# Another order of work on every engine, and the attention product in 32-row tiles

## The chip, the cores and the metric

One core of a Trainium2 chip. The metric is the device time of one execution in microseconds (us), the median of several runs. Its five engines run their own queues in order and meet at semaphores: TensorE (PE) does matmuls into the eight banks of PSUM, VectorE (DVE), ScalarE (ACT) and GpSimd (POOL) do the rest, SyncE (SP) issues transfers.

## The reference, cut to what matters

128 sequences of 32 tokens with 128 features first pass a small mixture of experts, then six layers of which each is a local attention and a gated feed-forward block:

```python
for i in range(DEPTH):                                   # 6
    x = attn_layer(shift_tokens(x), Wqkv[i], q_scale[i], k_scale[i], Wo[i]) + x
    x = ffn_layer(shift_tokens(x), ln_g[i], ln_b[i], W1[i], b1[i], W2[i], b2[i]) + x

# attn_layer: 16 heads of 64; q, k, v = split(x @ Wqkv)
q = l2norm(q) * qs;  k = l2norm(k) * ksc                 # then rotary, scaled by position
sim = einsum(q, k) * 8;  causal mask;  attn = softmax(sim)
out = einsum(attn, v) @ Wo
# ffn_layer
hg = layernorm(x) @ W1 + b1;  a, gate = split(hg);  return a * gelu(gate) @ W2 + b2
```

A sequence is as long as the attention window, so each sequence attends within itself.

## The kernel before, in words

After the experts the activations `x` stay on chip, features on partitions. Tokens are cut in tiles of 128 (four sequences), four tiles make a group of 512, eight groups make the batch. One **turn** works on one group; there are 48 of them (6 layers of 8 groups) in a loop, and one of each at the ends written out. A turn has four **tiles**, j = 0 to 3, and each engine has its own list of what it does in a tile (`turn` under each engine). Tile j projects q, k and v of token tile n, and, in a software pipeline, transposes and scores the tile before it (n-1), and multiplies probabilities with values, projects out and adds the result for the one before that (n-2). In j = 2 and 3 of each turn lies also the feed-forward block of the group before: mean, variance and deviation in j = 2, the two matmul layers in j = 3.

In one tile the work flows so:

- PE `project`: six chunks c of 512 columns (0, 1 are q; 2, 3 k; 4, 5 v), three matmuls each (L712 to L714), into the four banks of `a_ring`. ACT squares a chunk (`square`, L876), DVE multiplies it with the rotary tables (`rotary`, L1120: two instructions), which frees the bank. v chunks are copied out by ACT (`values`, L893).
- DVE sums the squares for the norms (`sum_squares`, L1127; `guard_sums`, L1134), ACT takes logarithm and exponential of them (`guess_norms`), POOL refines (`refine_norms`, L1032 to L1038). POOL adds the swapped rotary half (`swapped_add`, L1056) and multiplies q and then k by the norms (L1079), which raises `q_ready` and `k_ready`.
- PE `transpose_qk` (L727): four steps f of four 128x128 transposes, f = 0, 1 for q and 2, 3 for k, into the two banks of `x_ring`; ACT copies each out (`take_qkT`, L904). PE `score`: the mask (L738), then 64 small products with 64 rows and 32 columns (L747), into two banks of their own. DVE subtracts the maximum (L1141, L1143), ACT exponentiates, DVE sums and inverts (L1149, L1151), POOL multiplies by the inverse (L1086), DVE transposes blocks of 32x32 (`transpose_p`, L1109).
- ACT writes these blocks on the diagonal of `bd` in four copies (`block_diagonal`, L886), so that `attend` (L765) needs one 128-row matmul for each of 16 heads: 128x64 weights, 128 columns. ACT copies the result to `oT` in two halves (`take_oT`, L942), PE multiplies it with Wo (`project_out`, L781), DVE adds it to `x` (`add_attention`, L1160).

A float32 matmul shows in the trace as two records, each with its own weight load. The order is written out by hand in the `turn` functions; PE alternates one chunk of `project` with one step of `transpose_qk`, then does `score`, `attend` and `project_out`.

## Time and profile before

| | |
|---|---|
| median of 3 runs | 3508.35 us (3506.55 to 3508.96) |
| profiled execution | 3504.34 us, its span 3502.2 us |
| mean granted clock of TensorE | 0.979 |
| PE busy | 3037.6 us, 87% |
| PE weight loads | 2390.4 us, 68% |
| DVE busy | 2560.8 us, 73% |
| ACT busy | 2472.7 us, 71% |
| POOL busy | 2373.9 us, 68% |

The shares are averages over the whole span, in which the experts take the first 320 us or so. Matmuls are pipelined, so their durations overlap; what one costs the queue is read from start to start.

### The profile page before, as it was taken

The numbers are of one execution on the slowest core, as the hardware profiler recorded it, in microseconds if no ns is written. First come the engines' busy times: TensorE is split into PE (matmuls) and PEld (weight loads), VectorE is DVE, ScalarE is ACT, GpSimd is POOL, SyncE is SP. The second block draws the span as 40 slices with busy tenths as digits, with TensorE's granted clock in tenths as the row PEclk, the third lists the DMA queues.
The fourth block names the chain that finished last, engine by engine and source line by source line (L and its number), as shares of the span: only waits on it lengthen the run. The fifth ranks groups of instructions, "written<-read, shape, count | busy, mean of one in ns | idle before, by whom it ended". The sixth has DMA issues, their size and how long they took to land. (4 is left out here: it accounts for less than half of the span.)

```text
span 3502.2 us, 111426 instructions
## 1 busy us (share of the span) xinstructions
PE 3037.6 (87%) x43488; PEld 2390.4 (68%) x43488; DVE 2560.8 (73%) x4192; ACT 2472.7 (71%) x4683; POOL 2373.9 (68%) x2486
## 2 busy tenths in 40 slices
PE   8999688888888888888888888888888888888885
PEld 6777576666666666667666667666667676666664
DVE  6666677777777777777778777778777777777774
ACT  4444577777777777777777777777777777777774
POOL 2222676776776777777777767777777777777672
PEclk9999899999999999999999999999999999999998
DMA  3000000000000000000000000000000000000000
GB/s 107 0 0 0 24 1 2 1 1 2 31 1 2 1 1 1 31 1 1 1 1 1 31 1 1 2 1 7 26 1 1 2 1 7 4 1 1 2 1 25
DMA packets 8836, 28.23 MB, mean 8 GB/s; under 512 B 1310, under 2 KB 3100, under 8 KB 7708
## 3 DMA queue, kind: packets, MB, share of 16 engines
q1 hardware_dynamic: 8172, 24.23, 2.0%
q8 instruction: 224, 3.67, 0.4%
q10 hardware_dynamic: 432, 0.26, 0.0%
q14 instruction: 8, 0.07, 0.0%
HBM read 22.39 MB, written 2.10 MB: 7 GB/s over the span
## 5 line engine op out<-in xcount | busy, mean ns | idle before, releaser
L1056 POOL TENSOR_TENSOR rcos<-rcos,rsin 128x512 f32<-128x512 f32 x768 | 968.0, 1283 | 417.1 <-DVE rsin L1120 417.1
L876 ACT ACTIVATE sq<-psum 128x512 f32<-128x512 f32 x768 | 463.3, 603 | 471.0 <-PE psum L714 454.9
L1079 POOL TENSOR_TENSOR rcos<-rcos,rn 128x1024 f32<-128x1024 f32 x384 | 727.1, 1915 | 15.0
L1120 DVE TENSOR_TENSOR rcos<-psum,tab 128x512 f32<-128x512 f32 x768 | 525.2, 684 | 210.7 <-ACT sq L876 199.7
L727 PE MATMUL psum<-ident_sb,rcos 128*128 128x128 f32 x3072 | 476.8, 278 | 166.1 <-ACT qT L904 95.2
L727 PEld LDWEIGHTS psum<-ident_sb,rcos 128*128 128x128 f32 x3072 | 369.6, 141 | 329.2 <-POOL rcos L1079 121.1
L712 PE MATMUL psum<-wqkv_hi,xs_hi 128*128 128x512 f32 x1152 | 541.6, 470 | 38.2 <-issue 28.6
L1120 DVE TENSOR_TENSOR rsin<-psum,tab 128x512 f32<-128x512 f32 x768 | 521.5, 679 | 0.0
L765 PE MATMUL psum<-bd,v_sb 128*64 128x128 f32 x6144 | 394.0, 282 | 143.0 <-ACT bd L886 142.2
L886 ACT COPY bd<-pT 32x512 f32<-32x512 f32 x768 | 470.8, 613 | 13.0 <-DVE pT L1109 5.7
L714 PE MATMUL psum<-wqkv_hi,xs_lo 128*128 128x512 f32 x1152 | 465.6, 404 | 0.0
L713 PE MATMUL psum<-wqkv_lo,xs_hi 128*128 128x512 f32 x1152 | 460.9, 400 | 0.0
L1127 DVE TENSOR_REDUCE ss<-sq 128x16 f32<-128x1024 f32 x384 | 457.6, 1192 | 0.0
L765 PEld LDWEIGHTS psum<-bd,v_sb 128*64 128x64 f32 x6144 | 344.2, 140 | 163.3 <-ACT bd L886 157.9
L781 PEld LDWEIGHTS psum<-oT,wout_sb 128*128 128x128 f32 x3072 | 361.0, 191 | 121.3 <-ACT oT L942 98.8
L781 PE MATMUL psum<-oT,wout_sb 128*128 128x128 f32 x3072 | 383.5, 278 | 48.9 <-ACT oT L942 48.9
L1160 DVE TENSOR_TENSOR x<-psum,x 64x128 f32 (+1 forms) x384 | 110.9, 289 | 361.0 <-PE psum L781 358.1
L904 ACT COPY kT<-psum 128x512 f32<-128x512 f32 x384 | 220.8, 590 | 74.9 <-PE psum L727 74.8
L904 ACT COPY qT<-psum 128x512 f32<-128x512 f32 x384 | 225.4, 587 | 54.1 <-PE psum L727 54.1
L712 PEld LDWEIGHTS psum<-wqkv_hi,xs_hi 128*128 128x128 f32 x1152 | 223.3, 194 | 52.0 <-issue 42.9
L747 PEld LDWEIGHTS psum<-kT,qT 64*32 64x32 f32 x24576 | 226.2, 105 | 47.1 <-issue 46.8
L447 ACT ACTIVATE hid_hi<-psum 128x512 fp32r<-128x512 f32 x224 | 134.2, 599 | 173.7 <-PE psum L361 171.5
(120 smaller groups left out, 5415.0 us busy)
## 6 DMA issues: line engine op xcount, KB each, us to landing
wqkv_sb<-wqkv_dram SPq DMA_DIRECT2D x6, 1536.0 KB, 7.3
wout_sb<-wout_dram SPq DMA_DIRECT2D x6, 512.0 KB, 3.9
out_dram<-xin SPq DMA_DIRECT2D x8, 256.0 KB, 2.0
w_sb<-w_dram SPq DMA_DIRECT2D x6, 341.0 KB, 7.6
xin<-xT_in_dram SPq DMA_DIRECT2D x1, 1792.0 KB, 9.5
w_raw<-wi_dram SPq DMA_DIRECT2D x5, 256.0 KB, 2.7
w_raw<-wo_dram SPq DMA_DIRECT2D x5, 256.0 KB, 2.9
w_sb<-w_dram SPq DMA_DIRECT2D x6, 128.0 KB
```

The source lines that it names most:

```text
L712: nc.tensor.matmul(psum[:, b, :], xs_hi[:, j % 2, :], wqkv_hi[:, w], start=True, stop=False)
L713: nc.tensor.matmul(psum[:, b, :], xs_hi[:, j % 2, :], wqkv_lo[:, w], start=False, stop=False)
L714: nc.tensor.matmul(psum[:, b, :], xs_lo[:, j % 2, :], wqkv_hi[:, w], start=False, stop=True).then_inc(a_full[b], 1)
L727: last = nc.tensor.transpose(psum[:, X0 + b, i * P:(i + 1) * P], rcos[:, (j - 1) % 2, f, i * P:(i + 1) * P], ident_sb[:, :])
L765: last = nc.tensor.matmul(psum[64 * odd:64 * odd + 64, X0 + b, i * P:(i + 1) * P], v_sb[:, (j - 2) % 4, hh * HD:(hh + 1) * HD], bd[:, HP * ...
L781: last = nc.tensor.matmul(psum[:, X0 + b, 0:TILE], wout_sb[:, hp, :], oT[:, hp, :], start=hp == 0, stop=hp == HP - 1)
L876: nc.scalar.activation(sq[:, c, :], psum[:, b, :], ACT.Square).then_inc(sq_done, 1)
L886: last = nc.scalar.copy(bd[t, :, t], pT[t, :, :])
L1056: last = nc.gpsimd.tensor_tensor(c[:, :, own], c[:, :, own], s[:, :, other], ALU.add)
L1079: nc.gpsimd.tensor_tensor(t, t, rn[:, j % 2, HEADS * qk:HEADS * (qk + 1)].unsqueeze(2).to_broadcast([P, HEADS, HD]), ALU.mult).then_inc(re ...
L1120: last = nc.vector.tensor_tensor(dst.rearrange("p (h e) -> p h e", e=HD), src, tab[:, t:t + 1, :].to_broadcast([P, 8, HD]), ALU.mult)
L1127: return nc.vector.tensor_reduce(ss[:, j % 2, HEADS * qk:HEADS * (qk + 1), 0], sq[:, 2 * qk:2 * qk + 2, :].rearrange("p c (h e) -> p (c h) ...
```

## The change

- **PE.** The four chunks of q and k are projected in one run. Then come transposes f = 0, 1, chunk 4, transposes f = 2, the first half of `attend`, transposes f = 3, the second half of `attend`, chunk 5, in j = 3 the first feed-forward layer, then `score`, `project_out`, and in j = 3 the second feed-forward layer (before, it came ahead of `project_out`). `mean_x` goes behind chunk 4, `mean_square` ahead of `score`.
- **attend** uses the transposed probabilities `pT` directly, without `bd`: for each half f, each pair of heads, each of two sequences and each head of the pair one matmul of 32 rows, 64 weight columns and 32 columns, 64 of them in a tile where there were 16. The result goes into the two banks of `score`, not into `x_ring`; so `score` waits until `oT` is copied. `oT` is copied by one ACT instruction of 1024 elements a partition.
- **ACT.** `block_diagonal` is gone. Squares of chunks 0 to 2 come first; copies out of PSUM (q, k, `oT`, v) all stand ahead of `guess_norms`. `normalized` stands first in j = 3.
- **POOL.** The probabilities are multiplied by their inverse sums after q and before k is multiplied by its norms; `divide_deviation` comes ahead of `refine_norms`, `normalized_low` first in j = 3.
- **DVE.** Both `sum_squares` come after all four `rotary`; `transpose_p` has the same place in j = 3 as in the others; `add_attention` in j = 3 comes ahead of the feed-forward sum.

```diff
                 def attend(it, j, f):
                     m = it * GT + j - 2
-                    pe.wait_ge(bd_done, known(m + 1))
-                    for f in range(2):
...
+                    if f == 0:
+                        pe.wait_ge(pT_done, known(m + 1))
+                        pe.wait_ge(s_done, known(m + 1))
                         pe.wait_ge(const_loaded, 80)
-                        for i in range(4):
+                    else:
+                        pe.wait_ge(av_full, known(m * 4 + 2))
+
+                    for hp in range(HP):
+                        for o in range(2):
+                            t = slice(SEQ * (2 * f + o), SEQ * (2 * f + o + 1))
                             for odd in range(2):
-                                hh = 2 * (4 * f + i) + odd
+                                hh = 2 * hp + odd
+                                at = f * HP * SEQ + SEQ * hp
                                 last = nc.tensor.matmul(
-                                    psum[64 * odd:64 * odd + 64, X0 + b, i * P:(i + 1) * P],
-                                    v_sb[:, (j - 2) % 4, hh * HD:(hh + 1) * HD], bd[:, HP * odd + 4 * f + i, :],
+                                    psum[64 * odd:64 * odd + 64, S0 + o, at:at + SEQ],
+                                    v_sb[t, (j - 2) % 4, hh * HD:(hh + 1) * HD], pT[t, HP * odd + hp, :],
                                     start=True, stop=True)
...
                 def score(it, j):
                     pe.wait_ge(s_done, known(m))
+                    pe.wait_ge(oT_done, known(m))
...
             # PE
                 def turn(it):
...
+                        if front:
+                            for c in range(4):
                                 project(it, j, c)
+                        if cd:
+                            transpose_qk(it, j, 0)
+                            transpose_qk(it, j, 1)
+                        if front:
+                            project(it, j, 4)
+                        if mid:
                             mean_x(it)
+                        if cd:
+                            transpose_qk(it, j, 2)
+                        if ef:
+                            attend(it, j, 0)
+                        if cd:
+                            transpose_qk(it, j, 3)
+                        if ef:
+                            attend(it, j, 1)
+                        if front:
+                            project(it, j, 5)
+                        if mid:
+                            mean_square(it)
+                        if last:
                             ffn_up(it, j)
+                        if cd:
                             score(it, j)
+                        if ef:
+                            project_out(it, j)
+                        if last:
                             ffn_down(it, j)
...
             # ACT
+                def take_oT(it, j):
+                    m = it * GT + j - 2
+                    act.wait_ge(av_full, known(m * 4 + 4))
+                    nc.scalar.copy(oT[:, :, :].rearrange("p h (f o t) -> p o f h t", o=2, t=SEQ),
+                                   psum[:, S0:S0 + 2, :].rearrange("p o (f h t) -> p o f h t", f=2, t=SEQ)
+                                   ).then_inc(oT_done, 1)
...
             # POOL
                             refine_norms(it, j)
                             pool.wait_ge(rn_done, known(n + 1))
+                            pool.wait_ge(qadd_done, known(n + 1))
+                            multiply_norms(j, 0).then_inc(q_ready, 1)
                         if has_cd(it, j):
                             pool.wait_ge(rinv_done, known(n))
                             nc.gpsimd.tensor_tensor(p_sb[:, :, :], p_sb[:, :, :],
...
+                        if front:
+                            pool.wait_ge(kadd_done, known(n + 1))
+                            multiply_norms(j, 1).then_inc(k_ready, 1)
...
             # DVE
+                        if front:
                             rotary(it, j, 0)
                             rotary(it, j, 1)
+                        if ef:
                             transpose_p(it, j)
+                        if mid:
+                            centre(it)
+                        if front:
                             rotary(it, j, 2)
                             rotary(it, j, 3)
+                            sum_squares(j, 0)
                             sum_squares(j, 1).then_inc(dve_norm, 1)
                             guard_sums(it, j)
+                        if last:
+                            gate(it, j)
+                        if cd:
                             subtract_max(it, j)
...
+                        if ef:
                             add_attention(it, j)
+                        if cd:
                             sum_exp(it, j)
+                        if last:
+                            add_ffn(it, j)
```

## Rows read from the trace of the kernel before

**Rows 1.** Stages by time: length, busy us per engine (instructions), granted clock, DMA; tiles 1, 3.

```profile
1010.32:1023.58 13.26, 11.61 (x212) 9.60 (x212) 10.85 (x19) 10.06 (x21) 11.11 (x13) 1.00 0.00 0
...
1037.63:1062.47 24.84, 20.38 (x238) 15.28 (x239) 15.62 (x26) 15.93 (x28) 16.60 (x16) 0.93 0.01 2
```

**Rows 2.** The line L924, once a turn: durations, first and last start.

```profile
L924 ACT ACTIVATE xn<-xg,lp x48: 813/815/817, 462.2 to 3473.8; 128x512 f32<-128x512 f32 x48
```

**Rows 3.** PE in order of time in tile 1: start, length, line, idle before and releaser.

```profile
1014.23 0.60 PE L727 MATMUL psum<-ident_sb,rcos 128*128 128x128 f32 x4
1014.59 0.48 PE L712 MATMUL psum<-wqkv_hi,xs_hi 128*128 128x512 f32 x1
...
1016.07 0.39 PE L738 MATMUL psum<-mask_bf,ident_bf 128*128 128x256 bf16 x2
1016.39 1.29 PE L747 MATMUL psum<-kT,qT 64*32 64x32 f32 x128
1018.38 1.97 PE L765 MATMUL psum<-bd,v_sb 128*64 128x128 f32 x32 [0.70 <-ACT bd L886]
1020.81 2.02 PE L781 MATMUL psum<-oT,wout_sb 128*128 128x128 f32 x16 [0.47 <-ACT oT L942]
1022.59 0.49 PE L712 MATMUL psum<-wqkv_hi,xs_hi 128*128 128x512 f32 x1
...
1024.08 0.66 PE L727 MATMUL psum<-ident_sb,rcos 128*128 128x128 f32 x4 [0.54 <-POOL rcos L1079]
```

**Rows 4.** POOL in order of time, the same tile.

```profile
1018.34 2.51 POOL L1056 TENSOR_TENSOR rcos<-rcos,rsin 128x512 f32<-128x512 f32 x2 [1.59 <-DVE rsin L1120]
...
1022.12 3.77 POOL L1079 TENSOR_TENSOR rcos<-rcos,rn 128x1024 f32<-128x1024 f32 x2
1025.85 1.05 POOL L1086 TENSOR_TENSOR p_sb<-p_sb,rinv 128x512 f32<-128x512 f32 x1
```

**Rows 5.** DVE in order of time, the same tile.

```profile
1019.49 0.68 DVE L1141 TENSOR_REDUCE mx<-psum 128x16 f32<-128x512 f32 x1
...
1023.09 0.59 DVE L1160 TENSOR_TENSOR x<-psum,x 64x128 f32 x2 [2.19 <-PE psum L781]
1023.71 0.69 DVE L1149 TENSOR_REDUCE sums<-p_sb 128x16 f32<-128x512 f32 x1
...
1024.71 0.69 DVE L1120 TENSOR_TENSOR rcos<-psum,tab 128x512 f32<-128x512 f32 x1
```

**Rows 6.** ACT in order of time, the same tile.

```profile
1015.84 2.48 ACT L886 COPY bd<-pT 32x512 f32<-32x512 f32 x4
...
1020.10 1.05 ACT L942 COPY oT<-psum 128x512 f32<-128x512 f32 x2
```

**Rows 7.** PE in order of time, tile 2 (first row) and tile 3.

```profile
1033.98 1.10 PE L801 MATMUL psum<-xsq,mean_w 128*128 128x512 f32 x2 [0.29 <-ACT oT L942]
...
1043.31 0.66 PE L727 MATMUL psum<-ident_sb,rcos 128*128 128x128 f32 x4 [2.01 <-ACT qT L904]
...
1048.15 0.39 PE L812 MATMUL psum<-xn_hi,w_hi 128*85 128x512 f32 x1
...
1050.93 0.39 PE L738 MATMUL psum<-mask_bf,ident_bf 128*128 128x256 bf16 x2
...
1055.75 2.85 PE L827 MATMUL psum<-h,w_sb 128*128 128x512 f32 x6
...
1061.48 0.49 PE L712 MATMUL psum<-wqkv_hi,xs_hi 128*128 128x512 f32 x1 [1.10 <-issue]
```

**Rows 8.** ACT and POOL in order of time, tile 3.

```profile
1040.82 0.81 ACT L924 ACTIVATE xn<-xg,lp 128x512 f32<-128x512 f32 x1 [1.87 <-POOL xg L1042]
...
1054.48 0.24 POOL L1032 TENSOR_TENSOR nt_a<-y 128x32 f32<-128x32 f32 x1 [4.18 <-ACT y L935]
```

**Rows 9.** Weight loads grouped by line: busy us, mean ns of one, idle before, releasers.

```profile
L765 PEld LDWEIGHTS psum<-bd,v_sb 128*64 128x64 f32 x6144 | 344.2, 140 | 163.3 <-ACT bd L886 157.9 <-issue 3.3
...
L747 PEld LDWEIGHTS psum<-kT,qT 64*32 64x32 f32 x24576 | 226.2, 105 | 47.1 <-issue 46.8
```

251 lines of the change are left out of this document (105 added, 146 removed).

## The prediction, made before the change was run

> **What bounds the kernel now.** The order of reading was: the busy shares and slices of the page, the stages of one turn by time, the recurring line that gives the turn, then each engine's timeline through one tile, and the longest waits. The page shows no full engine and an even picture over 48 turns, so the question is what one turn waits for. The line that makes `xn` runs once a turn, 48 times [rows 2]: (3473.8 - 462.2) / 47 = 64.1 us a turn. The reader is to see in the stages that tile 1 takes 13.26 us and tile 3 24.84 us (23.35 in the next turn), and that in tile 1 PE is busy for 11.61, POOL 11.11, DVE 10.85, ACT 10.06 [rows 1]: none is full, all are near. So the bound is a chain that goes round through several engines, with PE as the fullest link.
>
> PE's timeline shows the gaps [rows 3]. `attend` waits 0.70 for the four `bd` copies of ACT, `project_out` 0.47 for `oT`, the next transposes 0.54 for POOL's product with the norms. On the others: POOL waits 1.59 for `rotary` of k, because DVE sums squares of q ahead of it [rows 4]; DVE waits 2.19 for `project_out` [rows 5]. In tile 3 it is worse: PE stands 2.01 behind ACT [rows 7], where ACT stood 1.87 before `xn` with the copy of `qT` queued behind it, and POOL stands 4.18 before it can refine the norms, since guess_norms on ACT comes behind gelus, a table load and `bd` [rows 8]. The clock granted in tile 3 is 0.93 of full [rows 1].
>
> **PE's own work, in us of its queue, start to start.** A chunk of `project`: from chunk 4 to the mask are two chunks, 1.48, so 0.74, six are 4.44 [rows 3]. Four transposes are 0.36, a tile has four such steps, 1.44. Mask 0.32 and scores 1.22 (1.29 with the end of the last): 1.54. `project_out`: 1.78 to the next chunk. `attend` before: 1.97. Sum before: 11.17, and 13.26 with the waits.
>
> **The new `attend`.** It has 64 matmuls, so 128 records of 32 rows, 64 weight columns, 32 moving columns. No row shows this form. Nearest from below: the scores, also 128 records with 32 moving columns, take 1.22, that is 9.5 ns each [rows 3]; there eight tiles of the array take turns, here four in each half. From the other side: the old form, 61 ns a record (1.97 / 32), two tiles taking turns [rows 3]; 128 of these would be 7.9. What sets the cost is probably the weights. Loads take 105 ns for 32 columns and 140 for 64 [rows 9]; 35 ns more for 32 more columns is about 1.1 ns a column at most, some 50 ns for 64, and over four tiles 13 ns. I take 15, near the scores' row since the shape is nearest to it: 1.9 for both halves, against 1.97. So the matmuls save nothing. They bring changes of shape between transposes and attend. Between mask and scores 0.1 of the 0.32 is not streaming (the two mask matmuls start 0.11 apart), so I take 0.1 for each of three such changes on the path, bounds 0 and 0.3. `attend` costs 2.2; PE's own tile is 11.4, nothing gained. The Trainium skill, TensorE: Matmul & The Clock Gate, section "Wait — 56ns, not 53.3ns?", says that matmuls never start closer than about 25 ns, however small. By that rule alone the 128 would be an estimated 3.2; the 9.5 ns of the scores speak against it here. What such a price would do is the second case below.
>
> **The edits, with what they remove.** The four `bd` copies cost ACT 2.48 a tile [rows 6] and PE the 0.70 wait. ACT keeps one copy to `oT` of 1024 elements; I take the 1.05 of the two halves [rows 6] (bounds 1.0 and 1.3: it writes in pieces of 32). ACT falls to about 7.6 of a tile and is never last. Its order (PSUM copies first) lets guess_norms follow the sums by 0.6. DVE's own work stays 10.85; `rotary` of k comes about 1.1 earlier, which takes away the 1.59 wait of POOL, and the sums of squares fall where POOL is busy with swapped adds. POOL's own work stays 11.11. Projecting q and k in one run costs nothing: banks 0 to 3 are free by then, and the transposes that had to wait for `q_ready` now have 2.2 us of chunks ahead of them, so the 0.54 wait goes. Nothing is added to SP, and no transfer moves. The memset of `bd` goes, once.
>
> **What is late next.** POOL now multiplies k by its norms behind the probabilities, and PE's `score` waits for the copy of `oT`, since both use the same banks. That closes a loop, which I follow from one `k_ready` to the next (rows 3 to 6, handoffs of 0.05 included): transposes f = 2, 0.41; first half of attend 1.05; transposes f = 3, 0.46; second half with its end 1.20; `oT` 1.10; mask and scores 1.60; from the start of `project_out` to the add on DVE 2.28 (1020.81 to 1023.09); add 0.62; sums and inverse 1.00; probabilities 1.05; k product 1.92 (3.77 for two). Sum 12.7 us. The queue behind each waiting instruction is in the loop or has slack: chunk 5 hides 0.74 of the `oT` copy, and PE stands 0.5 before `score`. POOL needs 11.1 of the 12.7, DVE 10.9.
>
> **The turn.** PE's view gives each tile as own work, plus 0.5 before `score`, plus the wait for `k_ready`. From the end of `project_out` to the next `k_ready` are 0.5 + 0.62 + 1.00 + 1.05 + 1.92 = 5.1, and PE has 4.4 ahead of it (four chunks, two steps of transposes, chunk 4).
> - Tile 1: 11.4 + 0.5 + 0.7 = 12.6, by the loop 12.7.
> - Tile 0: POOL has caught up by then, since the second feed-forward layer (2.68 of PE) lies between: 12.0.
> - Tile 2: mean and variance add 0.86 and 0.93 (two matmuls as in the first of rows 7), which cover both waits: 13.3.
> - Tile 3: 11.4, the first layer of 18 matmuls at 0.232 (twelve in 2.78, rows 7) 4.2, the second 2.7, `score` waits for nothing; 1.2 for `k_ready`, as POOL has `xg` to divide; 0.4 for the bank of chunk 5; half of the 1.10 that PE stands at the loop's end in this turn and not in the next [rows 7]: 20.5.
>
> Sum 58.5, against 64.1: 5.6 a turn. Most comes from tile 3 (24.1 in the mean of both turns, less 20.5), where the two waits and the late norms go. Over 47 turns 263 us. The first and last turns, written out, and the experts stay as they are; I put nothing for them. From the profiled execution's 3504.3 us (its span 3502.2 and 2.1 around it) this leaves 3241. It stood 4 us below the median of the runs, so about 3240 stands for both.
>
> **The rivals.**
> 1. The forecast, 3240, with its own range of 3130 to 3340: the lower end is `attend` at the scores' 9.5 ns and no cost for changing shape (1 us less in four tiles, 188 tiles: 3053 at the very least, if POOL didn't hold the tile above 11.7), the upper one a half-clock stretch that stays. Chance 0.70.
> 2. The small matmuls overlap only two deep: 50 ns of weights over two tiles, 25 ns a record, 3.2 for `attend`. The loop and PE's own work grow by 1.3 a tile, 188 tiles, 244 us: 3485. For it: weights of 64 columns take two of four column strips, so at most two matmuls differ in columns. Against it: the scores, where more than four records run at a time. The rule quoted above would end at the same place. Chance 0.10.
> 3. Slower: the same place at a higher price, 32-row tiles that don't load beside each other at all. `attend` lies twice on the loop and has no cover. The point from which it decides is a pair of halves of 1.9 + 5.6 / 4 = 3.3 us, 26 ns a record; at 50 ns (6.4) it is 4.5 more in 188 tiles, some 4090. Chance 0.09, the near edge of it far more than that end.
> 4. The order helps less than the loop says: the clock. In tile 3 PE still stands 1.2 and 0.5; if the granted clock falls there each turn as before (0.93 over 24.84 is 1.7 us), while PE is now nearly full, 1.7 in 47 turns, and waits of 0.3 in each tile that I missed, 56 us: 3380. For it: the rows of tile 3; against it: before, a 2.01 stall led to it. Chance 0.11.
> That the order isn't what the words say can be excluded: each queue follows its list.
>
> **How the numbers follow.** A measurement of this kernel can tell about 0.2%, 7 us. Range 3110 to 3470: it takes in the forecast, the fourth case and the near side of the second. Faster 0.88 (cases 1, 4 and most of 2), same 0.03, slower 0.09.
>
> **What would show it.** In the profile after: `attend` at 1.9 for 128 records of PE in two bursts (over 3.3 and the forecast falls); no wait for `bd`; POOL waiting under 0.5 for `rsin` and for `y`; tile 1 at 12.7, tile 3 at 20.5; PE waiting before transposes f = 2 for POOL's second product, and before the mask for `oT`. If tile 1 has shrunk by more than 1 us, `attend` or the `oT` copy is cheaper than I took it; if tile 3 hasn't shrunk by 3, its stalls were not what I named.

## The result and the profile after

The changed kernel takes 3428.93 us (median of 4 runs, 3425.47 to 3437.39) beside 3508.65 us of the kernel before (3506.55 to 3518.72) on the same chip: a ratio of 0.9771, with a 95% interval of 0.9745 to 0.9797. It is faster, by 80 us; the forecast was 268. The profiled execution took 3430.78 us, its span 3429.0, and the granted clock is 0.979 on the mean, as before.

From the page of the changed kernel: the busy time of each engine with the number of its instructions, and the queue that brings instructions to the core (packets, MB, share of 16 engines):

```profile
PE 3166.3 (92%) x61920; PEld 2480.7 (72%) x61920; DVE 2566.3 (75%) x4192; ACT 2045.1 (60%) x3723; POOL 2352.1 (69%) x2485
...
q8 instruction: 575, 9.42, 1.2%
```

PE went from 87% to 92%, ACT from 71% to 60% without the copies to `bd`; POOL and DVE do what they did. The second line had no part in the prediction. On the page of the kernel before it reads:

```profile
q8 instruction: 224, 3.67, 0.4%
```

The line that runs once a turn, in the changed kernel (instructions, ns, first and last start), answers to [rows 2]:

```profile
L927 ACT ACTIVATE xn<-xg,lp x48: 797/800/813, 455.6 to 3401.5; 128x512 f32<-128x512 f32 x48
```

(3401.5 - 455.6) / 47 = 62.7 us a turn, where it was 64.1: 1.4 less, 66 us in all; another 7 us came ahead of the first turn of the loop. The forecast had 58.5. One turn of the changed kernel by stages, tiles 2, 3, 0 and 1 (columns as in [rows 1]: stretch, length, busy time with count of PE, PE's weight loads, DVE, ACT and POOL, granted clock, DMA):

```profile
1005.21:1019.73 14.52, 13.98 (x316) 10.97 (x314) 11.56 (x19) 10.70 (x21) 10.87 (x14) 1.00 0.01 2
1019.73:1040.22 20.49, 19.32 (x334) 14.16 (x333) 15.12 (x26) 13.09 (x22) 15.53 (x16) 1.00 0.01 3
1040.22:1053.76 13.54, 12.28 (x308) 10.19 (x309) 10.20 (x16) 7.79 (x15) 9.92 (x11) 1.00 0.02 4
1053.76:1067.62 13.86, 12.40 (x311) 10.12 (x310) 10.84 (x18) 7.50 (x15) 10.96 (x12) 1.00 0.02 4
```

Tile 3 is what was forecast, 20.49. Its clock is 1.00 in this turn, 0.93 in the turn of [rows 1]. Tiles 0, 1 and 2 are longer than forecast, and tiles 0 and 1 longer than before. With the start of each tile's first chunk taken from the trace in turns 1 to 46 of the loop, the medians, and the mean of the whole turn, are:

| us | tile 0 | tile 1 | tile 2 | tile 3 | mean turn |
|---|---|---|---|---|---|
| before | 12.60 | 13.23 | 14.07 | 24.21 | 64.39 |
| forecast | 12.0 | 12.7 | 13.3 | 20.5 | 58.5 |
| changed | 13.64 | 13.85 | 14.17 | 20.43 | 62.98 |

So all of the gain is in tile 3, 3.8 us, and 1.8 of it are given back in the other three. PE's timeline through tiles 0 and 1 of the changed kernel (start, length, line, shapes, count, and in brackets the idle time before and what ended it) answers to [rows 3]:

```profile
1049.43 0.38 PE L738 MATMUL psum<-mask_bf,ident_bf 128*128 128x256 bf16 x2 [0.56 <-ACT oT L944]
1049.74 1.29 PE L747 MATMUL psum<-kT,qT 64*32 64x32 f32 x128
1051.02 1.46 PE L783 MATMUL psum<-oT,wout_sb 128*128 128x128 f32 x11
1053.18 0.82 PE L783 MATMUL psum<-oT,wout_sb 128*128 128x128 f32 x5 [0.70 <-issue]
...
1058.90 0.66 PE L726 MATMUL psum<-ident_sb,rcos 128*128 128x128 f32 x4 [0.55 <-POOL rcos L1072]
1059.49 1.13 PE L768 MATMUL psum<-pT,v_sb 32*64 32x32 f32 x64
1060.55 0.66 PE L726 MATMUL psum<-ident_sb,rcos 128*128 128x128 f32 x4
1061.14 1.13 PE L768 MATMUL psum<-pT,v_sb 32*64 32x32 f32 x64
1062.20 0.50 PE L711 MATMUL psum<-wqkv_hi,xs_hi 128*128 128x512 f32 x1
...
1063.58 0.39 PE L738 MATMUL psum<-mask_bf,ident_bf 128*128 128x256 bf16 x2 [0.41 <-issue]
1063.90 0.89 PE L747 MATMUL psum<-kT,qT 64*32 64x32 f32 x81
1065.28 0.61 PE L747 MATMUL psum<-kT,qT 64*32 64x32 f32 x47 [0.49 <-issue]
1065.81 2.05 PE L783 MATMUL psum<-oT,wout_sb 128*128 128x128 f32 x16
```

Three things are to be seen. Half of `attend` takes 1.06 from its start to the next line's (1059.49 to 1060.55), which is what the forecast had put. The four transposes beside it take 0.59 where 0.36 had been read between chunks. And two runs of matmuls that wait for nothing are torn: `project_out` stops after 11 of its 16 records, the scores after 81 of their 128, with "issue" in the bracket, time in which the engine waited for no other.

These stops are regular. Numbering the records of each such run in each turn and listing every gap over 0.23 us between two neighbours gives, for the changed kernel: tile 0, `project_out`, after record 11, in 47 of 47 turns, 1.02 from start to start on the mean; tile 1, scores, after record 81, 36 times, 0.57; tile 2, `project_out`, after record 15, 34 times, 0.56. With a dozen others the gaps add up to 91.7 us. In the kernel before they add up to 8.7, and the largest kind among them comes 4 times. A stop at the same matmul in each turn, while semaphores are raised at times that vary, speaks of the instruction stream and not of data. The starts and ends of the single instruction packets say the same: the stop of tile 0 above, from 1052.21 to 1053.18, ends 1.34 behind the landing of a packet that was under way from 1050.88 to 1051.84. How general that is stands behind the experiments.

The waits of the changed kernel (who, for whom, total us, times, longest):

```profile
POOL p_sb L1099 <- DVE rinv L1166: 296.6, 154, 12.0
...
POOL nt_a L1043 <- ACT y L938: 233.7, 144, 5.6
...
POOL rcos L1067 <- DVE rsin L1135: 84.5, 130, 1.4
...
PE psum L726 <- POOL rcos L1072: 62.7, 100, 4.1
...
PE psum L783 <- issue: 46.9, 79, 2.1
...
PE psum L738 <- ACT oT L944: 27.3, 46, 0.7
...
PE psum L768 <- DVE pT L1124: 3.6, 1, 3.6
```

The mask (L738) waits some 0.6 for `oT` in tile 0 and 0.4 in tile 1, where the same wait is put down to "issue"; before transposes f = 2 PE waits for POOL's second product, 0.55 in tile 1 and 0.44 in tile 3. Both waits stand where the forecast put them. `attend` waits for the probabilities only once in the execution. POOL's wait for the inverse sums is the large one, and it stands directly in front of the product that makes `k_ready`. Its wait for `y`, the guess at the norms, was forecast to fall under 0.5 and didn't: 1.6 on the mean of 144 times, and in tile 3 of the turn above 3.55, where [rows 8] had 4.18. POOL's timeline of the changed kernel:

```profile
1065.86 1.90 POOL L1072 TENSOR_TENSOR rcos<-rcos,rn 128x1024 f32<-128x1024 f32 x1
1069.79 1.05 POOL L1099 TENSOR_TENSOR p_sb<-p_sb,rinv 128x512 f32<-128x512 f32 x1 [2.03 <-DVE rinv L1166]
1070.80 1.91 POOL L1072 TENSOR_TENSOR rcos<-rcos,rn 128x1024 f32<-128x1024 f32 x1
```

POOL has nothing to do for 2.03 us with the product for k behind it in its queue.

### The profile page after: what moved, and what is told of

Its sections match the earlier page's. It is cut to its first block and busy times, and to the rows that moved or that the text cites. A ratio compares the mean times of both kernels' runs of the same rounds, so it can differ in the third digit from the quotient of the medians.

```text
span 3429.0 us, 147238 instructions
## 1 busy us (share of the span) xinstructions
PE 3166.3 (92%) x61920; PEld 2480.7 (72%) x61920; DVE 2566.3 (75%) x4192; ACT 2045.1 (60%) x3723; POOL 2352.1 (69%) x2485
## 3 DMA queue, kind: packets, MB, share of 16 engines
q8 instruction: 575, 9.42, 1.2%
## 5 line engine op out<-in xcount | busy, mean ns | idle before, releaser
L711 PE MATMUL psum<-wqkv_hi,xs_hi 128*128 128x512 f32 x1152 | 513.5, 446 | 47.3 <-DVE x L1204 18.7
L726 PE MATMUL psum<-ident_sb,rcos 128*128 128x128 f32 x3072 | 449.8, 280 | 62.7 <-POOL rcos L1072 62.7
L726 PEld LDWEIGHTS psum<-ident_sb,rcos 128*128 128x128 f32 x3072 | 351.1, 142 | 171.9 <-POOL rcos L1072 125.2
L783 PE MATMUL psum<-oT,wout_sb 128*128 128x128 f32 x3072 | 422.0, 287 | 48.3 <-issue 46.9
L768 PEld LDWEIGHTS psum<-pT,v_sb 32*64 32x64 f32 x24576 | 402.9, 135 | 71.6 <-issue 62.2
L768 PE MATMUL psum<-pT,v_sb 32*64 32x32 f32 x24576 | 448.6, 221 | 3.9 <-DVE pT L1124 3.6
L783 PEld LDWEIGHTS psum<-oT,wout_sb 128*128 128x128 f32 x3072 | 372.2, 195 | 75.0 <-issue 63.9
L1099 POOL TENSOR_TENSOR p_sb<-p_sb,rinv 128x512 f32<-128x512 f32 x192 | 201.5, 1050 | 296.7 <-DVE rinv L1166 296.6
L958 ACT ACTIVATE p_sb<-s_sb 128x512 f32<-128x512 f32 x192 | 121.0, 630 | 358.6 <-DVE s_sb L1158 358.6
L1156 DVE TENSOR_REDUCE mx<-psum 128x16 f32<-128x512 f32 x192 | 132.8, 692 | 229.8 <-PE psum L747 229.8
```

The costliest lines, as they stand in the source:

```text
L711: nc.tensor.matmul(psum[:, b, :], xs_hi[:, j % 2, :], wqkv_hi[:, w], start=True, stop=False)
L726: last = nc.tensor.transpose(psum[:, X0 + b, i * P:(i + 1) * P], rcos[:, (j - 1) % 2, f, i * P:(i + 1) * P], ident_sb[:, :])
L768: last = nc.tensor.matmul(psum[64 * odd:64 * odd + 64, S0 + o, at:at + SEQ], v_sb[t, (j - 2) % 4, hh * HD:(hh + 1) * HD], pT[t, HP * odd + ...
L783: last = nc.tensor.matmul(psum[:, X0 + b, 0:TILE], wout_sb[:, hp, :], oT[:, hp, :], start=hp == 0, stop=hp == HP - 1)
```

## The experiments

Four things could keep the turn at 62.7: the loop through POOL's order (A), the instruction stream of PE (B), the changes of shape around `attend` (C), and the clock. The 95% interval of each ratio is in brackets; all are against the kernel before.

**1. The product for k ahead of the probabilities again.** Edit to the changed kernel, POOL:

```diff
                         if has_cd(it, j):
                             pool.wait_ge(rinv_done, known(n))
                             nc.gpsimd.tensor_tensor(p_sb ...
-                        if front:
-                            pool.wait_ge(kadd_done, known(n + 1))
-                            multiply_norms(j, 1).then_inc(k_ready, 1)
# and the three removed lines ahead of "if has_cd(it, j):"
```

> The changed kernel with one thing undone: POOL multiplies k by its norms right after q, and the probabilities after that, as before. The trace of the changed kernel (3429 us) shows a loop of 13.87 us in tile 1: k_ready, transposes f = 2, attend, oT, score, project_out, add, sums, POOL's probabilities, the k product, the next k_ready; POOL stands idle 2.0 us ahead of the probabilities, which is enough for the k product (1.9). Theory A (that loop sets tiles 1, 2 and 3): k_ready comes 3 us earlier, PE's wait before transposes f = 2 (0.44, 0.55 and 0.4 in three tiles of a turn) goes, PE is full but for its instruction stalls, 1.4 us a turn less over 47 turns: about 3360. Theory B (PE's own queue and its stalls set the time, the wait only moves to another place): 3415 to 3430.

Measured: 3460.2 us (3445 to 3472), ratio 0.9863 (0.9823 to 0.9904), above both figures that were expected. The loop as the one thing that sets the time falls: the kernel is slower than the changed one by 31 us. Its waits:

```profile
POOL p_sb L1102 <- DVE rinv L1166: 71.3, 61, 13.0
...
PE psum L768 <- DVE pT L1124: 56.0, 98, 3.6
...
PE psum L726 <- POOL rcos L1072: 4.3, 2, 4.0
```

The wait of the transposes is gone (62.7 to 4.3) and one of `attend` for the probabilities has come (3.6 to 56.0). POOL's 2.03 in front of the product was the visible part of a loop with a second branch just as long. Tile 1 falls only from 13.85 to 13.61, as a new stop of the stream, 29 times 0.48 in the second half of `attend`, joins the old ones: the gaps add up to 104.8. The loss itself goes with the clock: it is at the lower level for 205 us of the execution, against 147 in the changed kernel, and at half the speed that is an estimated 29 us at most. Why it falls more often here is not shown.

**2. The new `attend` alone.** Edit to the kernel before, with its order kept:

```diff
-                    pe.wait_ge(bd_done, known(m + 1))
-                    for f in range(2):
+                    pe.wait_ge(pT_done, known(m + 1))
...
+                    for f in range(2):
+                        if f == 1:
+                            pe.wait_ge(half_done, known((m + 1) * 2))
+                        for hp in range(HP):
+                            for o in range(2):
+                                b = x_ring.bank(("av", j, o))
+                                t = slice(SEQ * (2 * f + o), SEQ * (2 * f + o + 1))
+                                for odd in range(2):
+                                    hh = 2 * hp + odd
+                                    at = f * HP * SEQ + SEQ * hp
+                                    last = nc.tensor.matmul(
+                                        psum[64 * odd:64 * odd + 64, X0 + b, at:at + SEQ],
+                                        v_sb[t, (j - 2) % 4, hh * HD:(hh + 1) * HD], pT[t, HP * odd + hp, :],
+                                        start=True, stop=True)
...
-                            block_diagonal(it, j)
```

> The kernel before with the new attend alone: 32-row products from pT, no bd and none of its four copies on ACT, the two halves one after the other where attend was, results in the two banks of the x ring, oT copied by two instructions. The order of every engine stays as before. Theory A (what attend brings is the copies it drops, and its own price is as small as in the changed kernel, 2 x 1.06 us): the 0.70 us wait for bd goes in tiles 0 and 1, 1.3 in tile 3 and guess_norms there comes 2.5 earlier; some 3 us a turn less, 3370 to 3400. Theory B (96 more records in a tile make PE fetch more instructions than it can hide, 0.5 us or more a tile): those 2 to 3 us come back, and it stays at 3480 to 3520.

Measured: 4095.3 us (4090 to 4098), ratio 1.1666 (1.1643 to 1.1688). That is far above both figures expected. PE's timeline of this kernel, tiles 0 and 1:

```profile
1040.25 0.42 PE L769 MATMUL psum<-pT,v_sb 32*64 32x32 f32 x12
1041.83 2.19 PE L769 MATMUL psum<-pT,v_sb 32*64 32x32 f32 x116 [1.17 <-issue]
1045.28 3.57 PE L786 MATMUL psum<-oT,wout_sb 128*128 128x128 f32 x16 [1.25 <-ACT oT L936]
...
1056.18 1.67 PE L769 MATMUL psum<-pT,v_sb 32*64 32x32 f32 x80
1059.35 1.51 PE L769 MATMUL psum<-pT,v_sb 32*64 32x32 f32 x48 [1.50 <-issue]
```

Here the 128 scores and the 128 records of `attend` stand back to back. The stream stops after record 12 of tile 0, 80 of tile 1 and 61 of tile 3, in all 47 turns, for 1.5 to 1.8 us each; with 0.3 between the halves in each tile, and smaller gaps in `project_out`, they add up to 326 us. The second cost is the clock: `project_out` takes 3.57 for 16 records, where 2.05 stand in the fence above, which is the lower level. Two stretches of this kernel (columns as before; the clock is the number ahead of the last two):

```profile
1019.78:1025.50 5.72, 4.15 (x258) 3.81 (x257) 5.61 (x7) 2.22 (x5) 4.46 (x6) 0.92 0.02 6
1025.50:1032.60 7.10, 5.85 (x23) 3.44 (x22) 2.13 (x5) 1.07 (x2) 1.93 (x2) 0.82 0.21 46
```

The first holds scores and `attend`, the second the larger matmuls behind them. The mean clock of the execution is 0.847, and it is at the lower level for 1253 us, against 147 in the changed kernel.

**3. As long, with fewer instructions.** Edits to the changed kernel; half of the scores is left out and the mask runs four times over, which takes the time that the scores took:

```diff
-                    for odd in range(2):
+                    for odd in (0, 1) * 4:
                         nc.tensor.matmul(psum[:, S0 + odd, 0:HP * SEQ], ident_bf[:, :], mask_bf[:, :, :],
...
-                    for hp in range(HP):
+                    for hp in range(HP // 2):
                         for odd in range(2):
                             rows = slice(64 * odd, 64 * odd + 64)
```

> The changed kernel with half of the score products left out (four of eight pairs of heads: 64 records of the 128 in a tile, 0.61 us) and the mask product done eight times instead of twice (six more of 0.107 us, 0.64 us), so that PE computes as long but has some 58 products, 116 instructions with their weight loads, fewer to fetch in a tile. Theory B (instruction fetch: PE stands 0.4 to 0.7 us a tile inside or next to scores and project_out with nothing to wait for, since its loop grew): most of these stalls go, 1.5 to 2.5 us a turn, 3310 to 3360. Theory A (the stalls belong to something else, as changes of the array's shape or PSUM): no change, 3420 to 3435.

Measured: 3381.8 us (3380 to 3387), ratio 0.964 (0.9621 to 0.9659), 47 us less than the changed kernel and between the two figures expected. A turn has 1028 matmul records, where the changed kernel has 1260 and the kernel before 876. All stops are gone: the gaps add up to 1.5 us. Tiles 0, 1 and 2 take 12.93, 13.28 and 13.76. PE's timeline in tile 1:

```profile
1040.62 0.66 PE L726 MATMUL psum<-ident_sb,rcos 128*128 128x128 f32 x4 [0.55 <-POOL rcos L1072]
1041.21 1.13 PE L768 MATMUL psum<-pT,v_sb 32*64 32x32 f32 x64
1042.27 0.66 PE L726 MATMUL psum<-ident_sb,rcos 128*128 128x128 f32 x4
...
1045.29 1.04 PE L738 MATMUL psum<-mask_bf,ident_bf 128*128 128x256 bf16 x8 [0.41 <-issue]
1046.27 0.76 PE L747 MATMUL psum<-kT,qT 64*32 64x32 f32 x64
```

From the mask to `project_out` are 1.68 (to 1046.97), against 1.60 forecast for the full work, so the time was kept and the instructions were not. The 0.55 before the transposes, the 0.59 for them and the 0.41 before the mask are the same. The last, though called "issue", is thus no stop of the stream but the end of the `oT` copy.

**4. Both halves of `attend` together.** Edit to the changed kernel, PE:

```diff
-                        if ef:
-                            attend(it, j, 0)
                         if cd:
                             transpose_qk(it, j, 3)
                         if ef:
+                            attend(it, j, 0)
                             attend(it, j, 1)
```

> The changed kernel with transposes f = 3 ahead of both halves of attend, which then stand side by side: two changes of the array's shape fewer in a tile, but the second half waits for the end of the first with nothing between them. In the trace of the changed kernel transposes f = 2 take 0.59 from start to start, against 0.36 to 0.40 where transposes or chunks follow. Theory C (changes of shape cost 0.2 each and are a good part of the miss): the two cost 0.4 less, the end of the first half 0.2 to 0.3 more, 0.1 to 0.2 a tile: 3395 to 3420. Theory B (fetch alone): 3429 to 3460, the wait between the halves.

Measured: 3531.7 us (3523 to 3538), ratio 1.0069 (1.0047 to 1.0091): 103 us slower than the changed kernel, above both figures expected. In tile 1 from transposes f = 2 to chunk 5 are 3.33, against 3.30 with the transposes between. Two changes of shape fewer save nothing, as the second half now waits 0.33 for the first to have left PE, in each tile. Transposes f = 3, now ahead, wait 0.62 in tile 2 for the bank that `mean_x` fills, which makes that tile 15.48, and the clock falls to 0.948 (365 us at the lower level, 218 more than in the changed kernel, by estimate up to 109 us of time). So the transposes between the halves pay for themselves: they cover the wait and leave the banks time. That the longer run of small matmuls is what lowers the clock is argued from the order alone.

**5 and 6. A quarter of the scores, with each order on POOL.** Three quarters of the scores are left out and 11 matmuls of the mask take their place; 912 records a turn. The second of these kernels has the product for k ahead of the probabilities as well, by the edit of experiment 1:

```diff
-                    for odd in range(2):
+                    for odd in (0, 1) * 5 + (0,):
...
-                    for hp in range(HP):
+                    for hp in range(HP // 4):
```

> As the run with half of the scores, one step further: two of eight pairs of heads scored, and the mask product eleven times, so that PE computes as long as in the changed kernel and has 3 pages (of 16 KB) of instructions less to fetch in a turn, about as many as the kernel before. The half run removed the stalls at fixed places in scores and project_out (91.7 us summed in the changed kernel, 1.5 in that run) and gained 47 us. Theory B (fetch of instructions is the whole of what these runs give back): the little that is left, PE standing ahead of the mask and at the loop's end, goes too: 3345 to 3375. Theory A (the half run took all of it): 3375 to 3385.

> The kernel with a quarter of the scores and POOL's k product ahead of the probabilities. In the changed kernel that edit alone lost 1% instead of winning 2%. Theory D (it lost since the instructions fetched while PE stood waiting for k_ready had then to be waited for elsewhere: attend took 1.30 instead of 1.06 in tile 1): with the fetch out of the way it wins its 0.4 to 0.5 us in two tiles, 30 to 50 us below the quarter run. Theory E (it loses since the probabilities come up to 1.9 us later where POOL is behind, so that DVE's transpose and attend wait, 0.81 in tile 3): equal to the quarter run or 10 to 40 us above it.

Measured: 3412.2 us (3406 to 3418), ratio 0.9742 (0.9722 to 0.9761), and 3393.5 us (3390 to 3398), ratio 0.9684 (0.9668 to 0.97). The first is slower than with half of the scores, although it runs fewer instructions, and above both figures expected. A stop is back in it, after record 100 of the 128 of `attend` in tile 3, 26 times in 47 turns, 0.70 from start to start on the mean. The line of its waits has the idle time between the matmuls alone:

```profile
PE psum L768 <- issue: 12.3, 24, 1.0
```

Over turns 1 to 46 tile 3 takes 22.8 on the mean with this stop, and in 22 of 25 such turns the clock falls within 3.5 us of it; without the stop tile 3 takes 20.7, and 3 of 21 turns see the clock fall. Stretches of tile 3 in a turn without the stop, where it fell all the same:

```profile
1010.50:1020.36 9.86, 8.96 (x85) 6.88 (x84) 8.09 (x15) 8.25 (x17) 9.17 (x11) 1.00 0.01 2
1020.36:1024.40 4.04, 4.04 (x136) 3.62 (x136) 4.04 (x6) 1.17 (x2) 4.04 (x5) 0.79 0.01 4
1024.50:1028.80 4.30, 4.30 (x10) 3.24 (x11) 0.60 (x2) 3.67 (x5) 2.35 (x2) 0.50 0.00 0
```

PE stands 0.90 before the second stretch, which holds transposes and `attend`; inside it the clock falls, and the matmuls of the feed-forward layer in the third run at 0.50. The median of tile 3 is 22.13. In the second kernel no regular stop is left (the gaps add up to 1 us), yet tile 3 stays at 22.04: the clock falls there without one. Tile 1 takes 12.76, against 13.21, which is the 19 us by which the whole is shorter, less than the 30 to 50 expected: the edit that lost 31 us in experiment 1 gains here. What an order is worth depends on what else is late.

**7 and 8. The new order alone, with each order on POOL.** Edits to the changed kernel: the old `attend` with `bd` and the `x_ring` banks, in one piece behind `score`; `block_diagonal` on ACT in the place where the copy to `oT` stood, that copy in its two halves ahead of the exponentials. The second kernel has the product for k ahead of the probabilities:

```diff
-                        if ef:
-                            attend(it, j, 0)
                         if cd:
                             transpose_qk(it, j, 3)
-                        if ef:
-                            attend(it, j, 1)
...
                         if ef:
+                            attend(it, j)
                             project_out(it, j)
...
             # ACT
                         if ef:
-                            take_oT(it, j)
+                            block_diagonal(it, j)
...
+                        if ef:
+                            take_oT(it, j, (0, 1))
                         if cd:
                             exponentials(it, j)
```

> The changed kernel's order on every engine with the attend of before: bd written by ACT in four copies behind take_qkT f = 3, 16 matmuls of 128 rows between score and project_out, results in the x ring, oT copied in two halves behind guess_norms. PE has the kernel before's number of instructions and no change of the array's shape between transposes. By the same loop as in the prediction: transposes f = 2, 3 0.80, chunk 5 0.75, mask and scores 1.60, attend at 3.75 when bd is written, project_out 2.43 behind it, add 2.3 later, then 0.62, 1.00, 1.05, 1.92: 13.1 us for tile 1, against 13.87 measured in the changed kernel. Theory A (order gives the gain, the new attend costs as much as it saves): 3380 to 3430. Theory B (the new attend, by freeing ACT, is what lets the order gain): 3450 to 3500.

> The order alone as in the run beside it, with POOL's k product ahead of the probabilities, as the kernel before has it. The loop through k_ready falls by 1.05 and by POOL's wait for the sums; what is left of it goes through the probabilities, their transpose, bd and attend. Theory D (k_ready is what is late): 20 to 80 us below the order alone. Theory E (the probabilities are late, by 1.9 us where POOL is behind, and bd and attend with them, with 2.5 us of copies between): 20 to 100 us above it.

Measured: 3560.7 us (3556 to 3566), ratio 1.0159 (1.0141 to 1.0177), and 3516.1 us (3509 to 3528), ratio 1.0041 (1.0022 to 1.006). Both figures named for the first were too low. Its waits on PE:

```profile
PE psum L813 <- ACT v_sb L904: 109.1, 47, 2.3
...
PE psum L766 <- ACT bd L898: 57.9, 83, 6.1
...
PE psum L748 <- issue: 31.4, 19, 2.5
```

In tile 3 the copy of v stands on ACT behind the four copies to `bd`, and the feed-forward layer waits for its bank, once a turn, 2.3 us. Tile 3 gains only 0.6 of 24.21. In these runs the order gains only once the copies to `bd` are gone. The first kernel has stops too, with no more instructions than the kernel before. The largest lies in the scores of tile 1, 19 times, 1.84 from start to start on the mean (the last of the lines above has its idle time alone). With the product for k first it comes 6 times; in the kernel before, at the same record 114, 4 times. The second lies 45 us below the first, as one of the two expectations had it. Together with experiment 2 the first gives a table of four:

| us | old order | new order |
|---|---|---|
| old `attend` | 3508.7 | 3560.7 |
| new `attend` | 4095.3 | 3428.9 |

Each part alone loses, 52 and 587 us; together they gain 80. With the product for k ahead of the probabilities, as the kernel before has it, the order alone loses 0.4%.

**9. The product for k ahead only in tile 0.** Edit to the changed kernel, POOL: as in experiment 1, under `j == 0` alone.

> The changed kernel with POOL's k product ahead of the probabilities in tile 0 alone, whose k_ready is the one that PE waits 0.55 us for in tile 1. With a quarter of the scores the edit in all tiles won 0.45 us in tile 1 and 19 us in all, and nothing in tiles 0, 2 and 3; in the full kernel it won 0.24 in tile 1 and lost 31 us in all. Theory D (the gain is in tile 1, the loss in the turns where POOL is late, at a new layer and in tile 3): 0.2 to 0.45 a turn less, 3405 to 3420. Theory E (any time won there goes into the instruction fetch that the wait covered): 3425 to 3435.

Measured: 3436.3 us (3422 to 3454, 6 runs), ratio 0.9795 (0.9769 to 0.9821), which can't be told from the changed kernel; the gain to 3405 or 3420 that one theory had isn't there. The stop in `attend` of tile 1 is back (23 times, 0.55), and the gaps add up to 104.8.

**10. Slow matmuls between the fast ones.** Edit to the changed kernel: in tiles 0 to 2 chunk 5 goes between the scores and `project_out`, on PE, and its copy behind guess_norms on ACT. The number of instructions stays.

```diff
-                        if front:
+                        if front and j == 3:
                             project(it, j, 5)
...
                         if cd:
                             score(it, j)
+                        if front and j < 3:
+                            project(it, j, 5)
```

> The changed kernel with chunk 5 of project between score and project_out in tiles 0 to 2 (its copy to v_sb behind guess_norms). PE has all its instructions, but the burst of attend, chunk 5, scores, project_out is broken by 0.7 us in which six instructions are enough. Theory B (the stalls at fixed places in scores and project_out are instructions that come late after 512 in 4 us): the stalls in project_out (1.02 us each in tile 0, 0.56 in tile 2) go, their sum falls from 91.7 to under 40 us. The time needn't fall: the chunk no longer covers the copy of oT, and project_out comes 0.7 later in the loop; 3420 to 3450. Theory A (the stalls belong to the form or place of project_out): they stay at 91.7, and the time goes to 3470 to 3520.

Measured: 3568.5 us (3568 to 3571), ratio 1.0174 (1.0159 to 1.0188), where 3450 was the most that the theory of the stream allowed. The longest new wait of this kernel:

```profile
PE psum L738 <- ACT oT L946: 69.6, 47, 1.5
```

As a remedy it fails. PE waits 1.5 for `oT` in one tile of each turn, now that nothing covers the copy, and the clock is down to 0.927 (522 us at the lower level). As a test of the stream it speaks clearly: the stops in `project_out` are gone but for 8 (in the changed kernel 81 in 94), and the gaps add up to 16.6. The one in the scores of tile 1 now comes after record 84, not 81: three matmuls of chunk 5 have left the stretch ahead of it, so it is at the same place of the stream. It comes half as often, 18 times, 0.47.

**11. The changed kernel again**, measured beside 9 and 10.

> The changed kernel once more, as the measure for the two beside it: 3425 to 3437 by every theory.

Measured: 3428.5 us (3425 to 3445), ratio 0.9789 (0.9767 to 0.9812). The stops come at the same three records, 46, 35 and 28 times, 83.9 us in all.

**12. An eighth of the scores.** Seven eighths are left out, 13 matmuls of the mask take their place; 856 records a turn, fewer than the kernel before has.

> The changed kernel with one of eight pairs of heads scored and the mask product thirteen times, so that PE computes as long, with 856 matmul records in a turn, fewer than the 876 of the kernel before (the changed kernel has 1260, the run with half 1028, with a quarter 912). The instruction queue moved 224 packets of 16 KB in the kernel before, 575 in the changed one, 479 and 431 in those two: 12, 10 and 9 a turn, but 4.7 before. Theory B2 (below some length the loop of PE stays in its instruction store and isn't fetched again; 876 lies below, 912 above): 215 to 230 packets, a step of some 200 where the line through the others would give 410. The time: since the quarter run shows no stall of note any more, 3380 to 3415 by clock alone; under 3370 if fetch cost more than the stalls at fixed places. Theory B1 (packets follow the length): about 410 packets.

Measured: 3411.6 us (3400 to 3418), ratio 0.9721 (0.9692 to 0.975). The instruction queue on its page:

```profile
q8 instruction: 224, 3.67, 0.5%
```

This is the count of the kernel before. So it is the length of the loop that decides how many packets come. Up to 876 matmul records (1752 matmul and weight load instructions) there are 224 packets, at 912 records 431, at 1028 records 479, at 1260 records 575; the edge lies between 876 and 912. Nor does the short loop do without packets: in the kernel before 7 and 2 come in turn, turn by turn, and in this one none, 2, 7 or 9. No time is seen to come with the lower count, as this kernel is level with the one with a quarter of the scores and 431 packets; but that one is at the lower clock for longer (232 us against 160), so the two effects are not told apart. One regular stop remains, in `attend` of tile 1, 23 times, 0.59, and all 23 lie in the 24 turns that get 6 packets or more. Its PE timeline:

```profile
1054.26 0.88 PE L768 MATMUL psum<-pT,v_sb 32*64 32x32 f32 x43
1055.55 0.54 PE L768 MATMUL psum<-pT,v_sb 32*64 32x32 f32 x21 [0.41 <-issue]
```

**What the stops are.** Five things hold together. They come at fixed records. They wait for nothing that the waits of the trace name. They go when fewer instructions run in the same time (3), or when slow matmuls come between (10). And their distances are those of blocks: between the stop of tile 0 and that of tile 1 lie 5 records of `project_out`, 12 + 8 + 3 of chunks and transposes, 4 + 64 + 4 + 64, 3 of chunk 5, 2 of the mask and 81 scores, 250 records or 500 instructions with their weight loads; to that of tile 2 another 374, or 748. A packet of the queue has 16 KB (9.42 MB / 575). If it holds 256 instructions, two and three packets are 512 and 768, and 12 and 20 are left over for the semaphore and register instructions, which the trace doesn't list. From 1260 to 1028 records the packets fall by 96 in 48 turns, 2 a turn, for 464 instructions; to 912 by 1 more, for 232. The Trainium skill, Runtime: NRT & Kernel Launch, section "Instruction fetch mechanics", has such blocks of 256 instructions, fetched by the sequencer itself; the distances and counts agree. It also has the cost of crossing a block as "mostly hidden"; here 91.7 us, 2.7% of the time, are not, and the measurement decides.

The fifth ties each stop to one packet. With the start and the duration of every instruction packet taken from the trace, PE goes on a fixed time behind a landing: in the changed kernel 1.19 to 1.60 us in all 47 stops of tile 0, 1.26 to 1.52 in the 36 of tile 1, 1.21 to 1.49 in the 34 of tile 2; in experiment 2 1.21 to 1.60 in all 141; in the first kernel of experiments 7 and 8, the order alone, 1.29 to 1.52 in the 19 of tile 1. Of all the gaps over 0.38 in scores, `attend` and `project_out` of the changed kernel 115 of 116 end between 1.15 and 1.65 us behind a landing, where a moment taken at random would with 9.5%. So a stop is a wait for the packet with the next instructions. From the start of such a packet to the first matmul behind the stop pass 2.2 to 3.0 us (once 1.7); the 128 records that 256 instructions hold take PE an estimated 1.2 us as scores (9.5 ns each) and 1.9 as `attend` (14.5 ns each). That is why bursts of small matmuls outrun the supply, and why longer ones between them (10) give it time.

Two things stay open: what PE's side does in the 1.2 to 1.6 us between the landing and the next matmul, and why the stops don't simply fall with the number of instructions. There are none at 1028 records, 26 at 912 and 23 at 856; where the edges of the blocks fall against the bursts probably matters as well, which no run here varies by itself.

## Why the prediction was right and wrong

The direction was right, 3428.9 lies in the range of 3110 to 3470, and the likeliest case missed: 3240, with its own range ending at 3340. Of the cases the fourth is the nearest, 3380 for the clock and small waits; the size is between it and the second, whose cause (25 ns a record) was not it. What failed is the sum for the turn, 58.5 where 62.98 came: it put nothing for the supply of 768 more instructions, whose stops add up to 1.95 a turn, and too little for the changes of shape, which took 1.4 more than put.

- **The price of `attend`: right.** Forecast 1.05 for a half with its change of shape, measured 1.06; within the half the records start 14.5 ns apart (0.916 from the first to the last of 64), against 15. The second and third cases fall by this alone. The lower bound, 9.5 ns of the scores, stands as well. The floor of about 25 ns from start to start (the Trainium skill, TensorE: Matmul & The Clock Gate, section "Wait — 56ns, not 53.3ns?") holds for the records of neither form. Counted in float32 matmuls of two records it would let `attend` pass, 29 ns, but not the scores, 17 ns; the measurement decides.
- **Tile 3: right in its length, in part by luck.** 20.5 forecast, 20.43 measured. The 2.01 of [rows 7] is gone, and so is the wait of `attend` for `bd`, 1.6 in this tile. But the late norms of [rows 8] are not: POOL still stands 3.55 for `y`. And two of the forecast's terms were too high, by as much as others were too low: the wait before transposes f = 2 is 0.67 over the start-to-start time without it (1.2 was put), the one for the bank of chunk 5 isn't there (0.4); PE's own work in the tile is 0.6 more, the first feed-forward layer 0.3. Behind the first turn 28 of the stretches at the lower clock began in this tile in the execution before, 9 in the one after; in tile 1 none before and 7 after.
- **The waits that go: right for two of four.** None for `bd`, the copy to `oT` 1015 ns (1.05 forecast). POOL waits for `rsin` 0.65 on the mean of 130 times and up to 1.4, against 1.1 on the mean of 384 before; under 0.5 was the sign named. For `y` it waits 1.6 on the mean of 144 times, and 2.1 of 96 before.
- **The loop: right in its members, wrong in its length.** From one `k_ready` to the next, 1058.84 to 1072.71, it takes 13.87, not 12.7. Seven terms of the sum hold within 0.05: the first half of `attend` 1.06, its second with the end 1.23, `project_out` to the add 2.31, the add 0.62, sums and inverse 1.05, the products 1.01 and 1.91. These don't: transposes f = 2 and f = 3, 0.65 and 0.59, against 0.41 and 0.46; mask and scores 2.23 against 1.60 (0.63 of it the stop); and 0.19 between the copy of `oT` and the mask, with the copy itself 0.08 shorter. These come to 1.1 of the 1.2.
- **The term that was left out: 768 more instructions a turn** (876 to 1260 records, each with its load). The prediction counted their time on the array and put nothing for their supply. It ought to have: the page has the queue's line, and the number of matmul records was known to grow by 44%. In the loop above it is the 0.63 of the scores; over the turn 91.7 / 47 = 1.95 of the 4.5 by which the mean turn (62.98) exceeds 58.5. That is the length of the stops and not yet their price: taken away, experiment 3, they gave back 47 us, 1.0 a turn, since tile 3 then took 0.5 more on the mean (21.08 against 20.62) and the wait for `k_ready` stayed.
- **The term that was mis-sized: a change of shape.** 0.1 each, bounds 0 to 0.3. From the last of four transposes to the next start are 0.028 where a chunk follows, and 0.203 where `attend` does, in every tile; from its last record to the next transposes or chunk 0.148, where its own records are 14.5 ns apart. The two steps of transposes with both halves come to 3.24 in tiles 0 and 2 and 3.30 in tiles 1 and 3, against 2.92 put: 0.35 a tile, 1.4 a turn. A wait of the queue isn't the reason, as the same 0.203 stands between the mask and the scores, with no wait between them in the code. That it is the change of shape, and not another trait of the smaller form, is argued; experiment 4, meant to show it, put a wait in its place.
- **Medians for means.** Tile 0 was forecast for an ordinary turn. In the first turn of each layer it takes 18.7 (16.0 before), so its mean is 14.31, 0.67 over the median.
- 1.95 + 1.4 + 0.7 are 4.05 of the 4.5. The rest, some 0.4, is not traced to one cause. With the 1.0 that experiment 3 gave back in place of the 1.95, it would be 1.4 that is left.
- **The clock (fourth case): right that it matters, not in what it does here.** The changed kernel is at the lower level for 147 us of the execution, the kernel before for 153. But the variants show it close by: 205, 365, 522 and 1253 us in experiments 1, 4, 10 and 2.
- **The order on POOL:** the prediction saw the k product behind the probabilities as what closes the loop, and by that its reversal should have gained. Experiment 1 shows two branches of one length; only with a short stream (experiment 6) does it gain, 19 us.

## What to carry to other kernels

Where a change cuts matmuls into smaller ones, count the instructions in the loop and not only their time on the array: read the instruction queue's line on the page, and look for "issue" in the middle of a run of equal matmuls, at the same record in each turn. Put longer matmuls between bursts of small ones; back to back they stopped the stream, and the clock was lower with them, at a cost of 17% here, in a kernel where the same matmuls interleaved are a gain of 2%. And test the parts of a change in both orders before judging one of them: here each alone is a loss.

## What the runs showed of the hardware

- Matmuls of 32 rows, 64 weight columns and 32 moving columns start 14.5 ns apart (64 records in 0.916 from first to last, 1.06 to the next line's), those of 64 rows and 32 weight columns 9.5 to 10 ns, weight loads included.
- From the last of four 128x128 transposes to the first of such matmuls are 0.203 from start to start, where a chunk follows in 0.028; from their last to the next transposes 0.148.
- PE's instruction stream stops at fixed records, two or three blocks of 256 instructions apart, where small matmuls run ahead of it: by 0.5 to 1.0 us on the mean in the changed kernel, by 1.5 to 1.8 where 256 records stand back to back (experiment 2). It goes on 1.2 to 1.6 us behind the landing of a 16 KB instruction packet, and 2.2 to 3.0 behind that packet's start.
- The instruction packets of the whole execution go from 224 to 431 as the loop grows from 876 to 912 matmul records a turn, and then grow with it. At 876 they still come, 7 and 2 in alternate turns.
- A second half of `attend` that directly follows the first and waits for its end costs 0.33; with four transposes between, the wait isn't seen.
- The granted clock fell to the lower level in and behind runs of small matmuls: with a wait of 0.90 ahead of them it was 0.79 within such a stretch and 0.50 behind it (the first kernel of experiments 5 and 6), with matmuls of 512 columns starting 0.43 apart where they had started 0.23 apart.
